# Quantising the FFN weights in other batches and on two engines, in a Perceiver layer's kernel

**Profile.** One profiled execution on the slowest core, in us unless ns is written; L12 is line 12 of the kernel. 1 busy time (PEld: TensorE's weight loads), 2 busy tenths in 40 slices (PEclk: granted clock), 3 DMA queues, 4 the chain that ended last, 5 costly groups with the idle time before them and its releaser, 6 DMA issues. The chain is left out here.

```text
span 1487.1 us, 21013 instructions
## 1 busy us (share of the span) xinstructions
PE 1373.5 (92%) x6306; PEld 1094.8 (74%) x6306; DVE 977.9 (66%) x1374; ACT 715.6 (48%) x1216; POOL 643.6 (43%) x490
## 2 busy tenths in 40 slices
PE   4999899999999999999989999999999997997268
PEld 3877678888888888888878878887888786874233
DVE  4747976565756564657547766676657775575877
ACT  3636554554455445544544355435543542462545
POOL 2605954472447244714453347234723542243410
PEclk9999999999999999999999999999999998998558
DMA  5692333424352335242514352435243545691000
GB/s 198 194 312 90 95 113 101 150 82 114 100 157 75 115 97 166 71 131 84 177 43 114 111 170 74 114 111 168 76 114 110 177 158 207 199 334 42 1 1 29
DMA packets 117568, 184.83 MB, mean 124 GB/s; under 512 B 11512, under 2 KB 48888, under 8 KB 117504
## 3 DMA queue, kind: packets, MB, share of 16 engines
q1 hardware_dynamic: 107872, 161.03, 34.1%
q0 software_dynamic: 7040, 19.40, 5.3%
q10 hardware_dynamic: 2592, 3.67, 0.7%
HBM read 149.99 MB, written 36.70 MB: 126 GB/s over the span
## 5 line engine op out<-in xcount | busy, mean ns | idle before, releaser
L82 PE MATMUL psum<-aq_hi,ct_hi 128*128 128x512 f32 (+1 forms) x832 | 328.0, 394 | 13.8 <-DVE ct_lo L534 13.5
L82 PE MATMUL psum<-p_hi,nat_hi 128*128 128x512 f32 (+1 forms) x832 | 331.0, 398 | 9.5 <-DVE ostage L587 9.5
L83 PE MATMUL psum<-aq_lo,ct_hi 128*128 128x512 f32 (+1 forms) x832 | 326.6, 393 | 0.0
L84 PE MATMUL psum<-aq_hi,ct_lo 128*128 128x512 f32 (+1 forms) x832 | 326.5, 392 | 0.0
L84 PE MATMUL psum<-p_hi,nat_lo 128*128 128x512 f32 (+1 forms) x832 | 326.5, 392 | 0.0
L83 PE MATMUL psum<-p_lo,nat_hi 128*128 128x512 f32 (+1 forms) x832 | 326.3, 392 | 0.0
L602 POOL TENSOR_TENSOR acc<-scores,acc 128x512 f32<-128x512 f32 (+1 forms) x176 | 279.5, 1588 | 87.8 <-ACT scores L504 78.3
L549 DVE TENSOR_TENSOR mx<-scores,mx 128x512 f32<-128x512 f32 (+1 forms) x176 | 139.8, 794 | 182.3 <-ACT scores L499 182.1
L499 ACT ACTIVATE scores<-psum 128x512 f32<-128x512 f32 (+1 forms) x208 | 124.3, 597 | 278.1 <-PE psum L84 277.9
L568 DVE TENSOR_TENSOR p_lo<-scores,p_hi 128x512 fp32r<-128x512 f32 (+1 forms) x208 | 182.0, 877 | 101.6 <-ACT p_hi L511 56.4
L504 ACT ACTIVATE scores<-scores 128x512 f32<-128x512 f32 (+1 forms) x208 | 129.4, 629 | 195.8 <-DVE scores L561 195.4
(11 more groups left out here) (191 smaller groups left out, 1367.9 us busy)
## 6 DMA issues: line engine op xcount, KB each, us to landing
rawt<-in_ctx_t SPq DMA_DIRECT2D x198, 256.0 KB, 2.8
nat_raw<-in_ctx SPq DMA_DIRECT2D x96, 256.0 KB, 2.7
ctx_sums<-ostage POOLq DMA_DIRECT2D x16, 1024.0 KB, 7.6
aq_raw<-in_L_ffn_w SPq DMA_DIRECT2D x64, 256.0 KB, 3.0
sums_raw<-ctx_sums SPq DMA_DIRECT2D x32, 512.0 KB, 7.1
absorbed_q<-stage SPq DMA_DIRECT2D x32, 448.0 KB, 6.6
aq_raw<-absorbed_q SPq DMA_DIRECT2D x56, 256.0 KB, 3.4
w_quantised<-w_out SPq DMA_DIRECT2D x24, 128.0 KB, 2.8
```

What stands on the lines that cost most here:

```text
L82: mm(out, wh, xh, start=first, stop=False)
L83: mm(out, wh, xl, start=False, stop=False)
L84: return mm(out, wl, xh, start=False, stop=last)
```

**Old kernel.**

| quantity | before |
|---|---|
| time, median of three runs (lowest to highest) | 1489.74 us (1485.54 to 1492.81) |
| the profiled execution: its own time, and its span in the trace | 1489.0 us, 1487.1 us |
| TensorE busy, share of the span | 1373.5 us, 92% |
| VectorE busy | 977.9 us, 66% |
| ScalarE busy | 715.6 us, 48% |
| GpSimd busy | 643.6 us, 43% |
| granted TensorE clock, mean over the span | 0.956 |
| second quantising step `w_out<-aq_raw` on VectorE | 32 times, median 1.398 us |
| first quantising step `aq_raw<-aq_raw,inv` on VectorE | 32 times, median 0.474 us |

**Computes.**

```python
q = (xn @ w_q).reshape(B, SQ, NUM_HEADS, DIM_HEAD)
k, v = jnp.split(context @ w_kv, 2, axis=-1)
...
attn = jax.nn.softmax(jnp.einsum('bqhd,bkhd->bhqk', q * SCALE, k), axis=-1)
out = jnp.einsum('bhqk,bkhd->bqhd', attn, v).reshape(B, SQ, INNER) @ w_out + b_out
...
def _quant_per_tensor(x):
    scale = jnp.maximum(jnp.max(jnp.abs(x)), MIN_RANGE) / QP
    return (_ste_round(x / scale), scale)
...
x = x + xattn(layernorm(x), ctx);  x = x + attn(layernorm(x))
x = x + ffn(layernorm(x))    # ffn: gelu(qlinear(x, w1, b1)), then qlinear(h, w2, b2)
```

**Change tried.** The maxima are taken in batches 0 to 2 (12, 12 and 8 pieces), and the quantising is done in batches 3 to 6; batch 7 has none. The second quantising step is an activation on ScalarE, one step of the stage's loop after VectorE's first. The maximum across partitions is issued on GpSimd after the P V stage of batch 2, and VectorE reads it after the scores stage that follows. The first three context tiles of the next unit are split at steps 4 to 6 of the P V stage, where steps 9 to 11 did it. At the start, ScalarE's queue loads the first five context tiles of the second unit, and two `p_lo` tiles are made ahead of the first P V stage, where four were. In the last batch, the value weights are split after the sums are scaled. The FFN weights are loaded into their tiles in the self attention. Turns 1 and 2 of VectorE and GpSimd, and those of SyncE, are written out, no loop.

```diff
-    def load_aq(sp, b, i, first=False):
+    def load_aq(sp, b, i, w_done=None):
         if i >= 2:
             sp.wait_ge(s_aq_lo, (b - 1) * QP + i - 1)
-        elif not first:
-            sp.wait_ge(s_wdone, 8 * (b - 1))
+        elif w_done is not None:
+            sp.wait_ge(s_wdone, w_done)
...
+    MAXIMA = [12, 12, 8]
...
-    def load_w(sp, b, i, turn, last=False):
-        w, chunk, cols = w_piece(turn, i)
+    def w_before(b, w):
+
+        return sum(MAXIMA[:b]) if w == "max" else W * b + W
+
+    def w_count(b, w):
+        return MAXIMA[b] if w == "max" else W
+
+    def w_of(b, i, w):
+        n = w_before(b, w) + i if w == "max" else 0
+        return w_piece(n // W, n % W) if w == "max" else w_piece(b - len(MAXIMA), i)
+
+    def load_w(sp, b, i, w):
+        m, chunk, cols = w_of(b, i, w)
         if i >= 2:
-            sp.wait_ge(s_wdone, W * b + i - 1)
-        elif last:
-            sp.wait_ge(s_wdone, W * b)
+            sp.wait_ge(s_wdone, w_before(b, w) + i - 1)
         else:
             sp.wait_ge(s_aq_lo, QP * (b + 1))
-        sp.dma_start(aq_raw[:, i % 2, :], w_rows[w][chunk, :, cols * D:(cols + 1) * D]).then_inc(s_wp[i % 2], 16)
+        sp.dma_start(aq_raw[:, i % 2, :], w_rows[m][chunk, :, cols * D:(cols + 1) * D]).then_inc(s_wp[i % 2], 16)
...
-    def v_w_scales(dve):
+    def v_w_amax(dve):
         dve.wait_ge(s_wdone, 2 * HC)
         dve.tensor_reduce(M["amax"][:, 0:2], M["w_amax"][:, :, :], AX.X, ALU.max).then_inc(s_wamax, 1)
+
+    def g_w_gmax(pool):
+        pool.wait_ge(s_wamax, 1)
+        pool.partition_all_reduce(M["gmax"][:, 0:2], M["amax"][:, 0:2], P, bass.bass_isa.ReduceOp.max).then_inc(s_wgmax, 1)
+
+    def v_w_scales(dve):
         dve.wait_ge(s_wgmax, 1)
         dve.tensor_scalar(M["scale"][:, 0:2], M["gmax"][:, 0:2], MIN_RANGE, 1.0 / QMAX, ALU.max, ALU.mult).then_inc(s_wscale, 1)
         dve.wait_ge(s_wscale, 1)
         dve.reciprocal(M["inv"][:, 0:2], M["scale"][:, 0:2]).then_inc(s_wscale, 1)
 
     def v_w_quantise(dve, b, i):
-        w = w_piece(b - 4, i)[0]
-        dve.wait_ge(s_wp[i % 2], 16 * (W // 2 * b + i // 2 + 1))
+        w = w_of(b, i, "quantise")[0]
+        dve.wait_ge(s_wp[i % 2], 8 * w_before(b, "quantise") + 16 * (i // 2 + 1))
         dve.wait_ge(s_wscale, 2)
         dve.tensor_scalar(aq_raw[:, i % 2, :], aq_raw[:, i % 2, :], M["inv"][:, w:w + 1], MAGIC,
                           ALU.mult, ALU.add).then_inc(s_wtmp, 1)
-        dve.wait_ge(s_wtmp, W * (b - 4) + i + 1)
+
+    def a_w_quantise(act, b, i):
+        t = b - len(MAXIMA)
+        act.wait_ge(s_wtmp, W * t + i + 1)
         if i >= 2:
-            dve.wait_ge(s_wst[i % 2], 16 * (W // 2 * (b - 4) + i // 2))
-        dve.tensor_scalar(M["w_out"][:, i % 2, :], aq_raw[:, i % 2, :], MAGIC, None, ALU.subtract).then_inc(s_wdone, 1)
-
-    def v_w_stored(dve, b):
+            act.wait_ge(s_wst[i % 2], 16 * (W // 2 * t + i // 2))
+        act.activation(M["w_out"][:, i % 2, :], aq_raw[:, i % 2, :], ACT.Copy, bias=-MAGIC).then_inc(s_wdone, 1)
+
+    def a_w_stored(act, b):
         for i in range(2):
-            dve.wait_ge(s_wst[i], 16 * (W // 2) * (b - 3))
+            act.wait_ge(s_wst[i], 16 * (W // 2) * (b - len(MAXIMA) + 1))
...
-            if next_s and KT - 4 <= k < KT - 1:
-                a_ct(act, u + 2, k - KT + 4)
+            if next_s and 4 <= k < 7:
+                a_ct(act, u + 2, k - 4)
             if wv and 5 <= k < 5 + C:
                 a_wv(act, k - 5)
+            if w == "quantise" and 2 <= k < W + 2:
+                a_w_quantise(act, b, k - 2)
             if w == "quantise" and W + 1 <= k < W + 3:
                 store_w(act, b, k - 3)
+        if w == "quantise":
+            a_w_stored(act, b)
...
-    def dve_pv(dve, b, half, first=False, next_s=True, w=None, wv=False):
+    def dve_pv(dve, b, half, first=False, next_s=True, w=None):
         u, v, vh = 2 * b + half, 2 * b + half + 1, 1 - half
-        late = range(EARLY, KT) if first else ()
-        for k in late[:3]:
+        late = range(2, KT) if first else ()
+        for k in late[:1]:
             v_plo(dve, 0, 0, k)
         v_mcol(dve, v)
-        for k in late[3:6]:
+        for k in late[1:4]:
             v_plo(dve, 0, 0, k)
         v_den(dve, u, first)
         for k in range(3):
             v_sub(dve, v, vh, k)
-        for k in late[6:]:
+        for k in late[4:]:
             v_plo(dve, 0, 0, k)
         for k in range(KT):
             if k + 3 < KT:
                 v_sub(dve, v, vh, k + 3)
             v_plo(dve, v, vh, k)
-            if w == "max" and 1 <= k <= W:
-                v_w_max(dve, b, k - 1)
-            if w == "quantise" and 1 <= k <= W:
-                v_w_quantise(dve, b, k - 1)
-            if wv and k >= KT - C:
-                v_wv(dve, k - KT + C)
-            if next_s and KT - 4 <= k < KT - 1:
-                v_ct(dve, u + 2, k - KT + 4)
-        if w == "quantise":
-            v_w_stored(dve, b)
+            if w and 1 <= k <= w_count(b, w):
+                (v_w_max if w == "max" else v_w_quantise)(dve, b, k - 1)
+            if next_s and 4 <= k < 7:
+                v_ct(dve, u + 2, k - 4)
...
             if k + 5 < KT:
                 load_rawt(act, 0, 0, k + 5)
+            elif 9 <= k < 12:
+                load_rawt(act, 0, 1, (k - 8) % 3)
         for k in range(3):
             a_ct(act, 1, k)
+            if k:
+                load_rawt(act, 0, 1, k + 2)
...
-            if 8 <= k < 8 + EARLY:
-                v_plo(dve, 0, 0, k - 8)
+            if k in (8, 10):
+                v_plo(dve, 0, 0, (k - 8) // 2)
...
     def sp_begin(sp):
-        for k in range(KT):
+        for k in range(5, KT):
             load_rawt(sp, 0, 1, k)
...
-        sp_w(sp, NB - 1, "quantise", last=True)
...
-        sp.wait_ge(s_used, N)
-        sp.dma_start(M["w1t"][:, :, :], dram["w1q"].rearrange("c p n -> p c n")).then_inc(M["s_w1t"], 16)
-        sp.dma_start(M["w2t"][:, :, :], dram["w2q"].rearrange("n p d -> p n d")).then_inc(M["s_w2t"], 16)
...
+            act_pv(act, NB - 1, 0, next_s=False, wv=True)
...
+            turn(1, w="max")
+            turn(2, w="max", scales=True)
             v_w_scales(dve)
-            with dve.Fori(4, NB - 1) as b:
+            with dve.Fori(3, NB - 1) as b:
                 turn(b, w="quantise")
-            dve_pv(dve, NB - 1, 0, next_s=False, w="quantise", wv=True)
+            dve_pv(dve, NB - 1, 0, next_s=False)
             for c in range(C):
                 v_out(dve, UNITS - 2, c)
+            for c in range(C):
+                v_wv(dve, c)
...
+            turn(1)
+            turn(2, scales=True)
+            with pool.Fori(3, NB - 1) as b:
...
+            sp.dma_start(M["w1t"][:, :, :], dram["w1q"].rearrange("c p n -> p c n")).then_inc(M["s_w1t"], 16)
+            sp.dma_start(M["w2t"][:, :, :], dram["w2q"].rearrange("n p d -> p n d")).then_inc(M["s_w2t"], 16)
```

More of the change, by code:

```diff
@@ L627, in w_piece, with sp_w @@
         return (0, turn, i) if i < 4 else (1, 4 * turn + i - 4, 0)
-    def load_w(sp, b, i, turn, last=False):
-        w, chunk, cols = w_piece(turn, i)
+    def w_before(b, w):
[7 more added lines that the diff above has]
+        m, chunk, cols = w_of(b, i, w)
         if i >= 2:
-            sp.wait_ge(s_wdone, W * b + i - 1)
-        elif last:
-            sp.wait_ge(s_wdone, W * b)
+            sp.wait_ge(s_wdone, w_before(b, w) + i - 1)
         else:
             sp.wait_ge(s_aq_lo, QP * (b + 1))
-        sp.dma_start(aq_raw[:, i % 2, :], w_rows[w][chunk, :, cols * D:(cols + 1) * D]).then_inc(s_wp[i % 2], 16)
+        sp.dma_start(aq_raw[:, i % 2, :], w_rows[m][chunk, :, cols * D:(cols + 1) * D]).then_inc(s_wp[i % 2], 16)
     def store_w(eng, b, i):
-        w, chunk, cols = w_piece(b - 4, i)
+        w, chunk, cols = w_of(b, i, "quantise")
         dst = (dram["w2q"] if w else dram["w1q"])[chunk, :, cols * D:(cols + 1) * D]
         if i >= W - 2:
-            eng.wait_ge(s_wdone, W * b + i + 1)
+            eng.wait_ge(s_wdone, w_before(b, "quantise") + i + 1)
         eng.dma_start(dst, M["w_out"][:, i % 2, :]).then_inc(s_wst[i % 2], 16)
-    def sp_w(sp, b, w, last=False):
-        for i in range(W):
-            load_w(sp, b, i, b if w == "max" else b - 4, last)
+    def sp_w(sp, b, w):
+        for i in range(w_count(b, w)):
+            load_w(sp, b, i, w)
             if w == "quantise" and i >= 2:
@@ L651, in v_w_max @@
     def v_w_max(dve, b, i):
-        w, chunk, cols = w_piece(b, i)
-        dve.wait_ge(s_wp[i % 2], 16 * (W // 2 * b + i // 2 + 1))
+        w, chunk, cols = w_of(b, i, "max")
+        dve.wait_ge(s_wp[i % 2], 8 * w_before(b, "max") + 16 * (i // 2 + 1))
         at = chunk if w else 4 * chunk + cols
-        dve.tensor_reduce(M["w_amax"][:, w, bass.ds(at, 1)], aq_raw[:, i % 2, :], AX.X, ALU.max,
+        dve.tensor_reduce(M["w_amax"][:, w, at:at + 1], aq_raw[:, i % 2, :], AX.X, ALU.max,
                           apply_absolute_value=True).then_inc(s_wdone, 1)
```

(48 more changed lines are left out.)

**Estimate beforehand.** The prediction took TensorE to bound the attention loop, its few waits costing more than their idle time through a lower clock. Terms of 10 + 8 + 4.5 + 3 = 25.5 us gave about 1464 us, range 1455 to 1476.

**Effect.** The edit saved 1.6% of the run time.

| | before | after |
|---|---|---|
| time, median (lowest to highest) | 1488.93 us (1485.54 to 1492.81, 4 runs) | 1465.34 us (1463.72 to 1467.43, 4 runs) |
| span of the profiled execution | 1487.1 us | 1461.9 us |
| TensorE's waits on `ct_lo` | 13.5 us, 10 times | 12.0 us, 7 times |
| on `ostage` in the last batch | 9.5 us | 2.2 us |
| on the row maximum | 4.3 and 4.1 us | 1.0 us |

The ratio of the times is 0.9842, with a 95% interval of 0.9813 to 0.987. The medians differ by 23.6 us.

The account below looks back on a forecast made before the run.

Parts of the forecast that it names:

- the first term: P V stages of batches 4 to 6: less quantising on VectorE and an earlier tile split end three TensorE waits, 10 us.
- the start: Start of the kernel: two fewer p_lo ahead of the row maximum, and tiles loaded on ScalarE's queue, gain 3 us.
- ScalarE's step and the earlier split, as one cause: P V stages with quantising: one step to ScalarE and tiles split mid-stage, counted together for the 10 us.
- The last batch: Last batch: quantising kept VectorE from scaling the sums, TensorE's 9.5 us wait; some 2 us must stay, 8 us gained.
- The maximum: Maximum across partitions: removing TensorE's 4.1 us wait gains 5 us, counted as 4.5 because GpSimd is late for one stage.
- The way to slower: Four batches: ScalarE frees piece buffers late, VectorE waits for loads, stages start some 8 us late: about 1500 us; slower 0.03.

**Why the prediction came out as it did.**

The prediction gave 1464 us with a range of 1455 to 1476, and 1465.34 us was measured. Its sum of 25.5 us met the 25.1 us that the traces show, by the start of the same instruction in each stage before and after, up to the end of the last batch's first stage; its four terms were 10, 8, 4.5 and 3 us, and they measured 8.4, 8.1, 4.3 and 4.3. That the sum comes so close is in part luck: the first term was too large by about what the last was too small, and executions of the same code differ by up to 4 us there.

The main cause is, for the most part, the one it named: in the P V stages with quantising, VectorE came late to the work that TensorE wanted next. These stages gave 16.5 of the 25.1 us (3.2, 3.4 and 1.8 us in batches 4 to 6, 8.1 us in the last batch). VectorE at the end of such a stage before, then TensorE:

```profile
858.15 1.41 DVE L675 TENSOR_SCALAR w_out<-aq_raw 128x512 bf16<-128x512 f32 x1
...
860.67 0.68 DVE L534 TENSOR_TENSOR ct_lo<-rawt,ct_hi 128x512 fp32r<-128x512 f32 x1
```

```profile
861.73 0.77 PE L82 MATMUL psum<-aq_hi,ct_hi 128*128 128x512 f32 x1 [1.57 <-DVE ct_lo L534]
```

ScalarE's `ct_hi` for this tile was there at 858.8 us; VectorE, with the quantising step in its order, came to it at 860.7. In the kernel after, with the second step back on VectorE and the context tiles split late again, the waits of 1.5 us returned in every quantising batch and the time rose from 1465.34 to 1479.06 us, some 5 us of it in the first turn, batch 0 (see the start, below). With the two quantising steps of each piece on VectorE and the old order of the value weights put back in the last batch alone, its wait returned to 9.1 us (9.5 before) and the time rose to 1471.72 us.

**TensorE's three waits for a first context tile (`ct_lo`), 3 x 3.3 = 10 us.** The mis-sized term: 8.4 us. I priced all three by one stretch, in which the clock had fallen. The idle time was the same (1.57, 1.54 and 1.55 us), but after the third the matmuls went on 0.23 us apart, at 2.4 GHz, and it cost 1.8 us. In one execution of the kernel with ScalarE's step and the earlier split both undone such a wait cost 4.7 us. A short wait has no fixed price, only its idle time as a lower bound.

**ScalarE's step and the earlier split, as one cause.** The prediction took them together; the runs separate them. With only the split late again, TensorE had no wait in the quantising batches. With only the step back on VectorE, the early split left waits of 0.3 to 1.0 us, which cost 5.0 us in all four batches. So ScalarE's step does the work there.

**The last batch, 8 us.** Measured 8.1 us. The remainder of some 2 us, which I put down to the last `p_lo` ahead of the scaling, is 2.2 us. But "the quantising kept VectorE from scaling" was only a part of the cause: with the quantising steps put back alone the wait is 4.6 us, with the value weights split ahead of the scaling alone 3.3 us, with both 9.1 us. I did not name this order, so the size of this term came right by a cause that was half named.

**The maximum, 5 us less half a microsecond for GpSimd.** The net of 4.5 us measured 4.3, by luck: two errors cancel. The removed wait gave 6.5 us: I compared the 67 matmuls of its 20 us with a stretch of 90, but short transposes fall into it, and undisturbed it holds 97, as the trace after shows. GpSimd's lateness cost 2.2 us, not 0.5: around the reduction, recorded with 0.37 us, GpSimd did nothing else for 13 us. For most of the time ahead of it the input was not there either; but behind it the first `nat_lo`, whose input was there at 562.9 us, began only at 568.1, 5.2 us late. GpSimd and what waited behind it, after:

```profile
560.63 0.37 POOL L675 PARTITION_ALL_REDUCE gmax<-amax  x1 [5.61 <-DVE amax L671]
...
568.12 4.63 POOL L607 TENSOR_TENSOR nat_lo<-nat_raw,nat_hi 128x512 fp32r<-128x512 f32 x3 [7.11 <-issue]
...
569.83 0.33 SPq L475 DMA_DIRECT2D nat_raw<-in_ctx  x1
...
570.20 0.43 SPq L469 DMA_DIRECT2D rawt<-in_ctx_t  x1
...
573.02 0.63 ACT L491 ACTIVATE ct_hi<-rawt 128x512 fp32r<-128x512 f32 x1 [2.98 <-DMA rawt<-in_ctx_t]
...
580.26 1.75 DVE L534 TENSOR_TENSOR ct_lo<-rawt,ct_hi 128x512 fp32r<-128x512 f32 x1
```

`nat_lo` frees the buffer of the next context rows; their load stands in SyncE's queue ahead of the next context tile, so that tile came late too, and TensorE waited 1.86 us at 582 us. VectorE added a part of that wait: the `ct_lo` that ended it took 1.75 us beside GpSimd's `nat_lo`, where others take 0.68. No run here takes the reduction away; this chain is read from the trace. In the three kernels that differ from after in the last batch alone, the stretch is 1.8, 3.9 and 2.3 us longer than before.

**The start, 3 us, "the least sure".** Measured 4.3 us, and 2.4 to 4.0 in the other three executions of the same code; one of its two reasons shows. The row maximum came sooner (1.0 us of waiting for 4.3); no run puts the two `p_lo` tiles back alone. Loading tiles on ScalarE's queue shortened nothing: the wait for the second unit's first tile is 3.36 us, 3.48 before. Its load was issued at 100.99 us before and at 103.25 us after, behind ScalarE's other work; 1.2 us of this is that all of it runs later in the trace after. Its issue and the split, after:

```profile
103.25 0.33 ACTq L469 DMA_DIRECT2D rawt<-in_ctx_t  x1
...
107.76 1.15 ACT L491 ACTIVATE ct_hi<-rawt 128x512 fp32r<-128x512 f32 x2 [1.12 <-DMA rawt<-in_ctx_t]
```

And a step was missing: the `p_lo` tiles taken from the start run in the first P V stage, and make VectorE late there. With only the context tiles split late as before, TensorE waited 6.3 us after that stage (2.4 us in the kernel after, 0.7 us before), and the kernel took 1470.39 us. The early split pays in the first turn, where the prediction did not look for it.

**The way to slower** (ScalarE frees the buffers late, VectorE waits for loads, some 1500 us) did not occur: ScalarE's step took 0.63 us, and after the quantising stages of batches 3 to 6 TensorE did not wait at all.

**What to carry to other kernels.**

Where one engine is the bound, price each of its waits on its own, by when the same instruction of each stage starts in both traces: that showed two errors of 1.5 and 1.7 us which cancelled in the sum. An engine that is idle for a third of the span can still be the last at a stage's end; what counts is how much work stands in its order ahead of what the bound engine wants next, and two small pieces there can cost more together than the sum of each alone. When work is moved into another stage, look for what it makes late there, as the delayed `p_lo` tiles and the reduction on GpSimd did.

**What was not expected of the hardware.**

VectorE lost 32 steps of about 1.4 us, and yet it was busy for 25.1 us more. The mean `ct_lo` went from 846 to 999 ns, the mean `p_lo` from 877 to 954 ns, and the mean first quantising step from 602 to 957 ns. The rows show that these times hold waiting. GpSimd and VectorE, after:

```profile
838.62 1.33 POOL L602 TENSOR_TENSOR acc<-scores,acc 128x512 f32<-128x512 f32 x1 [2.31 <-ACT scores L504]
838.72 1.78 DVE L534 TENSOR_TENSOR ct_lo<-rawt,ct_hi 128x512 fp32r<-128x512 f32 x1
```

And the second quantising step on VectorE, before, first alone, then beside a sum on GpSimd:

```profile
1210.60 0.43 DVE L675 TENSOR_SCALAR w_out<-aq_raw 128x512 bf16<-128x512 f32 x1
...
1212.36 1.41 POOL L602 TENSOR_TENSOR acc<-scores,acc 128x512 f32<-128x512 f32 x1 [2.08 <-ACT scores L504]
1212.66 1.40 DVE L675 TENSOR_SCALAR w_out<-aq_raw 128x512 bf16<-128x512 f32 x1
```

The `ct_lo` that begins 0.10 us after GpSimd's sum takes 1.78 us, where others take 0.68, and ends 0.55 us after it. The quantising step takes 0.43 us alone and 1.40 us beside a sum, and ends 0.29 us after that. The Trainium skill's page "SBUF — State Buffer", section "SBUF: two separate sides", says that VectorE and GpSimd share a pair of ports under an exclusive lock, so that one waits for the other's whole instruction; these rows agree. So the step of 1.4 us that the change moved was 0.43 us of work and about 1 us of waiting for GpSimd, and with the tiles split earlier, beside GpSimd's sums, other instructions of VectorE wait in its place. A run bears this out: with only the split late again the mean `ct_lo` was 829 ns, and VectorE was busy for 958.1 us, 19.8 us less than before.

The reduction across partitions is recorded with 0.37 us. In the kernel before, its input was there at 745.3 us and GpSimd free at 746.4, and yet the engine stood idle for 5.7 us ahead of it and 7.4 us behind it:

```profile
752.02 0.37 POOL L1261 PARTITION_ALL_REDUCE gmax<-amax  x1 [5.67 <-issue]
759.80 2.53 POOL L613 TENSOR_TENSOR aq_lo<-aq_raw,aq_hi 128x512 fp32r<-128x512 f32 x2 [7.41 <-issue]
```
